# A transformer block on eight cores: the MoE router moved from attention to the V projection, LayerNorm's last step deferred, RoPE buffers separated

## The chip, the cores and the metric

The kernel runs on all eight cores of one Trainium2 chip. Each core works on one of the eight sequences of the batch (4096 tokens of 1024 features), with its own copy of all weights and no communication. The metric is the device time in microseconds (us) of the slowest core; lower is better.

## The reference

Per sequence `x` (4096 x 1024, float32), with `xn` its LayerNorm:

```python
xn = _layernorm(x, axis=-1)
x = x + attn(xn, wq, wk, wv, wo) + ffn(xn, router_w, wg_r, wu_r, wd_r, wg_s, wu_s, wd_s)
```

`attn` projects q, k and v (1024 x 1024 each), applies RoPE over the whole width of q and k, takes a softmax over all 4096 keys of `q k / 32` (one head of width 1024) and projects with `wo`. `ffn` is a mixture of experts without dropping: two shared experts (width 512) and sixteen routed ones (width 256), SiLU-gated. The router computes `softmax(xn @ router_w)` over 16 experts, keeps the two largest, divides them by their sum, and weights the routed experts with them (zero for the others); all sixteen experts are computed for all tokens.

## The kernel before, in words

The program is written out by hand for five instruction streams: PE ("T"), DVE ("V"), ACT ("S"), SP's DMA queue ("Y") and GpSimd's DMA queue ("G"). `Plan.op` appends an instruction to its engine's stream with the semaphore values it waits for; `replay` (line 98 is its wait, line 101 the instruction, so all instructions carry line 101 in the profile) emits the streams. Each stream runs strictly in the order in which it was written, so the order of the Python calls is the schedule. A `Buf` keeps the last writers and readers of a tile; `begin()` gives what a new writer has to wait for. `gload` issues loads on GpSimd's queue, which convert float32 to bf16 on the way and rotate over four semaphores (a fifth load waits for the first); `yd` issues on SP's queue over eight semaphores; `ad` on ACT's. `new_phase` makes every engine wait for everything before it.

The work has four stages, each over eight tiles of 512 tokens.

1. K stage (`phase_b1`), nine rounds `tt`, each with eight steps `j`. A round normalizes tile `tt` and, beside it, projects K of tile `tt-1`. `emit_ln(tt, s4)` handles 128 tokens at every even `j`: it loads `x` into one of two buffers `b_x` (SP), sums squares on ACT (`b_sq`) and the row on DVE, forms mean and variance in tiny DVE operations (`b_st`), takes Sqrt on ACT and the reciprocal on DVE, and writes the normalized rows `b_xntok` (DVE). `emit_trans` transposes four 128x128 blocks of it per step on PE through PSUM banks 0 and 1, with ACT copying each to `b_xnt`. The projection of step `j` is eight matmuls of 128x512; `rope_step` of step `j-1` follows: ACT copies the PSUM bank to `b_kraw`, PE swaps neighbouring rows with the matrix `pswapS`, DVE copies that to `b_kswp`, multiplies raw by the cosine table (`b_ct`) into `b_kt` and swapped by the sine table (`b_stl`), and adds into `Kfm`. The tables are loaded by SP, two buffers each, one step ahead. In a step the calls come in the order: LayerNorm (even `j`), table loads, projection, RoPE of the step before, transposes. The tile is also spilled to DRAM (`xn_sp`). Round 0 has no projection, round 8 no LayerNorm.
2. V stage (`phase_b2`): `wvT` is loaded in two halves of eight DMAs each, then GpSimd's queue converts all expert weights from float32 to bf16 in DRAM (`wgu_bf`, `wdr_bf`, 32 DMAs). Meanwhile PE projects V per 128 tokens in two halves of eight matmuls, ACT copies to `Vs`. The normalized tile is reloaded from `xn_sp` into one of two buffers `c_xnt`.
3. Attention (`phase_d`): per q tile of 512 tokens the router's matmuls (`d_rws`) for the whole tile, then the q projection with `rope_step` over eight steps, then four blocks of 128 queries: scores (64 matmuls against `Kfm`), exponentials on ACT, transposes of the probabilities, 64 matmuls with `Vs`, normalization into `Ot`, transposes, output projection (16 matmuls with `d_woTh`), two stores. After a block come the 14 tiny operations of the router's softmax and top 2 on DVE (`d_pe`, `d_msk`, `d_eq`, `d_r`, one exponential on ACT) and, one block later, `emit_combT`: a transposition of the 128x16 gates on PE and a copy on ACT (`d_cbt`). `qraw` and `qswp` are the two halves of one tile `d_sc2`, which is also `Ot`; all three go by the same `Buf`. `wqT` comes in eight groups of eight small DMAs, one group per step `j`.
4. FFN (`phase_f`): loads the gates of all tokens (`f_combT`, eight DMAs), shared weights by GpSimd and expert weights by SP; 16 routed and 2 shared experts per tile, accumulated in all eight PSUM banks.

## Time and profile before

| | us |
|---|---|
| median of the two timed runs | 4290.29 (4285.87 and 4294.71) |
| the profiled execution, whole | 4286.61 |
| its span on core 1, the slowest | 4285.1 |
| spans of the eight cores | 4270.1 to 4285.1 |
| PE busy in that span | 3502.5 (82%) |
| DVE, ACT, GpSimd busy | 1471.8, 609.2, 63.6 |
| mean granted clock of PE | 0.91 of full speed |

The profile is that of core 1. Times in it run from the first instruction. Granted clock 1.00 is 2.4 GHz, 0.50 is 1.2 GHz, and what lies between is a mean over a stretch. The stages end near 395 (K), 664 (V), 2470 (attention) and 4285 us (FFN). A line of the timeline gives start, duration, engine, operation with output and inputs, and in brackets how long the engine was idle before and what released it.

### The profile page before, as it was taken

How to read it: one execution, taken by the hardware profiler on the slowest of the kernel's cores; microseconds unless marked ns; L12 is line 12 of the kernel's file. 1: busy time of each engine (PE TensorE's matmuls, PEld its weight loads, DVE VectorE, ACT ScalarE, POOL GpSimd, SP SyncE). 2: the span in 40 equal slices, each digit the busy share in tenths (PEclk: the TensorE clock that was granted, in tenths of full speed). 3: DMA queues.
4: the chain of work that ended last, by engine and by line, in shares of the span. 5: the costliest groups of instructions: out<-in, count | busy, mean ns of one | idle time of the engine just before them, and what ended most of it. 6: DMA issues, size and time to landing. Idle time of an engine off the chain costs nothing.

```text
span 4285.1 us, 49633 instructions; the slowest of 8 cores (4270.1 to 4285.1 us)
## 1 busy us (share of the span) xinstructions
PE 3502.5 (82%) x15904; PEld 1519.9 (35%) x15904; DVE 1471.8 (34%) x3681; ACT 609.2 (14%) x1507; POOL 63.6 (1%) x126
## 2 busy tenths in 40 slices
PE   4665554878787878788787859999999999999999
PEld 1222221333333333333333324444444444444443
DVE  4664002434434343433434323232323232323231
ACT  3332111111111111111111101010101010101010
POOL 0000003000000000000000000000000000000000
PEclk8777777999899889888989879999999999999999
DMA  5456997010101010100000064444434343435242
GB/s 143 156 164 159 134 126 122 6 55 6 55 6 55 6 45 16 39 22 25 33 20 31 8 165 146 143 147 138 148 138 157 128 167 118 177 112 183 98 168 89
DMA packets 121452, 412.60 MB, mean 96 GB/s; under 512 B 22752, under 2 KB 33248, under 8 KB 98800
## 3 DMA queue, kind: packets, MB, share of 16 engines
q1 hardware_dynamic: 105808, 361.15, 25.1%
q0 software_dynamic: 14240, 39.89, 7.4%
q10 hardware_dynamic: 1152, 8.39, 0.5%
q8 instruction: 135, 2.21, 0.2%
q14 instruction: 117, 0.96, 0.1%
HBM read 415.57 MB, written 58.85 MB: 111 GB/s over the span
## 4 chain that ended last, share of the span: by engine, by line
PE 69%; DMA 13%; DVE 8%; issue 6%; ACT 4%; DVEq 0%; POOL 0%; SPq 0%; ACTq 0%; POOLq 0%
PE pb L101 69%; DMA wdr_bf<-wdr 6%; DMA f_wd<-wdr_bf 3%; DVE d_sc L101 2%; DMA b_x<-x 2%; ACT d_P L101 2%; DVE b_st L101 1%; DVE d_OT L101 1%; DMA f_xnt<-xn_sp 1%; ACT d_sc L101 1%; DVE d_qfm L101 1%; DMA f_wgu<-wgu_bf 1%; DVEq L98 0%; DMA d_stl<-stab 0%; DVE b_kswp L101 0%
## 5 line engine op out<-in xcount | busy, mean ns | idle before, releaser
L101 PE MATMUL pb<-f_xnt,f_wgu 128*128 128x512 bf16 x4096 | 907.2, 380 | 40.7 <-DMA f_xnt<-xn_sp 39.5
L101 PE MATMUL pb<-Vs,d_PT 128*128 128x512 bf16 x2048 | 553.3, 408 | 93.8 <-DVE d_PT L101 93.8
L101 PEld LDWEIGHTS pb<-f_xnt,f_wgu 128*128 128x128 bf16 x4096 | 391.9, 98 | 525.9 <-issue 72.1
L101 PE MATMUL pb<-f_wd,f_h 128*128 128x512 bf16 x2048 | 456.4, 380 | 36.2 <-DMA f_wd<-wdr_bf 21.7
L101 PE MATMUL pb<-Kfm,d_qfm 128*128 128x512 bf16 x2048 | 462.0, 388 | 12.0 <-ACT d_cbt L101 12.0
L101 DVE SCALAR_TENSOR_TENSOR f_uu<-pb,f_cb 128x512 bf16<-128x512 f32 x256 | 177.0, 691 | 574.7 <-PE pb L101 574.7
L101 DVE CAST d_PT<-pb 128x128 bf16<-128x128 f32 x1024 | 289.6, 291 | 235.2 <-PE pb L101 235.2
L101 ACT ACTIVATE f_sg<-pb 128x512 bf16<-128x512 f32 x256 | 152.8, 597 | 1309.5 <-PE pb L101 1228.3
L101 PEld LDWEIGHTS pb<-f_wd,f_h 128*128 128x128 bf16 x2048 | 193.2, 98 | 299.4 <-issue 84.7
L101 PEld LDWEIGHTS pb<-Kfm,d_qfm 128*128 128x128 bf16 x2048 | 202.2, 99 | 262.5 <-issue 34.9
L101 PEld LDWEIGHTS pb<-Vs,d_PT 128*128 128x128 bf16 x2048 | 172.2, 104 | 244.8 <-issue 130.8
L101 PE MATMUL pb<-identS,d_P 128*128 128x128 bf16 x1024 | 229.4, 229 | 22.9 <-ACT d_P L101 22.9
L101 DVE TENSOR_TENSOR f_acc<-pb,f_x 128x512 f32<-128x512 f32 x64 | 43.9, 687 | 529.9 <-PE pb L101 508.3
L101 PE MATMUL pb<-c_wvT,c_xnt 128*128 128x512 bf16 x512 | 128.7, 418 | 115.2 <-DMA c_xnt<-xn_sp 89.0
L101 ACT ACTIVATE d_P<-pb,d_nmp 128x512 bf16<-128x512 f32 x256 | 172.5, 685 | 316.7 <-PE pb L101 316.7
L101 PE MATMUL pb<-d_woTh,d_OT 128*128 128x512 bf16 x512 | 177.4, 522 | 17.5 <-DVE d_OT L101 17.5
L101 PE MATMUL pb<-b_xnt,b_wkT 128*128 128x512 bf16 x512 | 168.0, 490 | 4.1 <-ACT b_xnt L101 4.1
L101 PEld LDWEIGHTS pb<-identS,d_P 128*128 128x128 bf16 x1024 | 106.3, 104 | 164.0 <-issue 65.5
L101 PE MATMUL pb<-d_xnt,d_wqT 128*128 128x512 bf16 x512 | 132.9, 409 | 14.8 <-DMA d_wqT<-wqT 14.8
L101 DVE TENSOR_REDUCE d_la<-d_lp 128x1 f32<-128x8 f32 x32 | 5.2, 161 | 390.9 <-ACT d_P L101 390.9
L101 PE MATMUL pb<-d_sc,pswapS 128*128 128x512 bf16 x64 | 27.3, 427 | 118.0 <-ACT d_sc L101 118.0
L101 PE MATMUL pb<-f_xnt,f_wgs 128*128 128x512 bf16 x512 | 120.9, 379 | 0.0
(87 smaller groups left out, 2282.0 us busy)
## 6 DMA issues: line engine op xcount, KB each, us to landing
f_wgu<-wgu_bf SPq DMA_DIRECT2D x128, 1024.0 KB, 4.9
f_wd<-wdr_bf SPq DMA_DIRECT2D x128, 512.0 KB, 3.4
b_x<-x SPq DMA_DIRECT2D x32, 512.0 KB, 5.1
b_ct<-ctab SPq DMA_DIRECT2D x64, 256.0 KB, 3.0
b_stl<-stab SPq DMA_DIRECT2D x64, 256.0 KB, 3.6
wgu_bf<-wgu POOLq DMA_DIRECT2D x16, 1024.0 KB, 31.2
d_ct<-ctab SPq DMA_DIRECT2D x64, 256.0 KB, 2.7
d_stl<-stab SPq DMA_DIRECT2D x64, 256.0 KB, 2.9
```

What stands on the lines that cost most here:

```text
L101: inst = getattr(eng, meth)(*args, **kw)
```

## The change

- `emit_ln` no longer writes the normalized rows. It computes `1/std` and `-mean/std` into a pair `b_nbr` (two buffers), with one DVE operation fewer before Sqrt and one more after the reciprocal. A new function `emit_xn` writes `b_xntok = x * (1/std) + (-mean/std)`.
- In a step of the K stage the calls now come in the order: table loads, projection, RoPE of the step before, `emit_xn` for the 128 tokens of two steps ago (even `j` from 2), `emit_ln` (even `j`), transposes. The last `emit_xn` of a tile comes at `j` = 7, before the transposes.
- The router moves from `phase_d` to `phase_b2`: per 128 tokens eight matmuls 128x16 behind the two V halves, the same DVE chain and exponential, and two blocks later the transposition of the gates with a copy, now on DVE, into one tile `combT` for all tokens, stored once at the end of the stage.
- `wvT` and `wqT` are loaded in one DMA each, the router's weights with `wvT`. In the FFN one DMA loads the gates.
- In `phase_d`, `qraw`, `qswp` and `Ot` are three tiles with a `Buf` each.

```diff
@@ phase_b1, emit_ln @@
                 tv1 = P.op("V", "tensor_scalar", stt[4][:, :], stt[0][:, :],
-                           1.0 / D, None, ALU.mult,
-                           waits=bs4.begin() + bs0.rd(), inc="V")
-                tv2 = P.op("V", "tensor_sub", stt[4][:, :], stt[4][:, :],
-                           stt[3][:, :],
...
+                           1.0 / D, stt[3][:, :], ALU.mult, ALU.subtract,
...
+                tnb = P.op("V", "tensor_scalar", nbr[:, 0:1], stt[2][:, :],
+                           nbr[:, 1:2], -1.0, ALU.mult, ALU.mult,
+                           waits=[self.mark("V", trc)] + bs2.rd(), inc="V")
...
+        def emit_xn(tt, s4):
...
                 txn = P.op("V", "tensor_scalar", xn_tok[:, :], xb[:, :],
-                           stt[2][:, :], stt[5][:, :], ALU.subtract, ALU.mult,
...
+                           nbr[:, 1:2], nbr[:, 0:1], ALU.mult, ALU.add,
+                           waits=bxn.begin() + self._xn_w[p], inc="V")
@@ phase_b1, step j @@
             for j in range(NCH):
-                if cur is not None and j % 2 == 0:
-                    emit_ln(cur, j // 2)
                 if prv is not None:
...
+                if cur is not None and j >= 2 and j % 2 == 0:
+                    emit_xn(cur, j // 2 - 1)
+                if cur is not None and j % 2 == 0:
+                    emit_ln(cur, j // 2)
                 if cur is not None and j >= 2:
+                    if j == 7:
+                        emit_xn(cur, 3)
                     emit_trans(cur, tgrp)
@@ phase_b2 @@
-        tok_wv = [self.gload([(wvT[:, c * D + h * 512:c * D + h * 512 + 512],
...
+        tok_wv = self.gload([(wvT[:, :], self.wT_d["wvT"]),
+                             (rws[:, :], self.rw_d)])
...
+                bank = 2
+                trt = self.mm_group(
+                    bank, self.pb[bank][:, 0:NE],
+                    [(xnt[:, c * 512 + q0:c * 512 + q0 + 128],
+                      rws[:, c * NE:(c + 1) * NE]) for c in range(NCH)],
+                    waits=bxt.rd() + [tok_wv])
+                bxt.read(self.mark("T", trt))
+                if len(self._cb_pend) >= 2:
+                    self._emit_combT(*self._cb_pend.pop(0))
...
+        while self._cb_pend:
+            self._emit_combT(*self._cb_pend.pop(0))
+        self.tok_cbsp = self.yd(self.cbsp_d, combT[:16, :],
+                                waits=self.B("combT").rd())
@@ phase_d @@
+        qraw = self.sb("d_qraw", [128, 512], BF16)
+        qswp = self.sb("d_qswp", [128, 512], BF16)
...
+        Ot = self.sb("d_O", [128, D], BF16)
...
-        sc2 = self.sb("d_sc2", [128, D], BF16)
-        Ot = sc2
...
-        tok_wqj = [self.gload(
...
+        tok_wq = self.gload([(wqT[:, :], self.wT_d["wqT"])])
...
-            for s4 in range(4):
-                q0 = s4 * 128
-                trt = self.mm_group(
-                    s4, self.pb[s4][:, 0:NE],
...
-                        "d_sc2", "d_sc2", "d_ct%d" % pcs,
+                        "d_qraw", "d_qswp", "d_ct%d" % pcs,
...
-            if self._cb_pend:
-                emit_combT(*self._cb_pend.pop(0))
-                spill_cbt(qt - 1)
...
-                if len(self._cb_pend) >= 1:
-                    emit_combT(*self._cb_pend.pop(0))
...
@@ phase_f @@
-        t_cbt = [self.yd(combT[:16, tt * 512:tt * 512 + 512],
...
+        t_cb = self.yd(combT[:16, :], self.cbsp_d, waits=[self.tok_cbsp])
```

On ACT in the K stage, two steps (even, then odd) of a round stand like this before (`b_sq` is Square with its sum, `b_st` Sqrt, `b_kraw` the copy of K, `b_xnt` the copies of transposes):

```order
L101 ACTIVATE b_sq,b_st<-b_x 128x1024
L101 ACTIVATE b_st<-b_st 128x1
L101 CAST b_kraw<-pb 128x512
L101 CAST b_xnt<-pb 128x128 x4
L101 CAST b_kraw<-pb 128x512
L101 CAST b_xnt<-pb 128x128 x4
```

and like this now (`b_nbr` is Sqrt):

```order
L101 CAST b_kraw<-pb 128x512
L101 ACTIVATE b_sq,b_st<-b_x 128x1024
L101 ACTIVATE b_nbr<-b_st 128x1
L101 CAST b_xnt<-pb 128x128 x4
L101 CAST b_kraw<-pb 128x512
L101 CAST b_xnt<-pb 128x128 x4
```

The even step's copy of K has moved from behind Sqrt to ahead of Square, so that of the two only the copies of the transposes follow Sqrt.

On DVE the same two steps before (`b_st` are the LayerNorm's sums and small operations):

```order
L101 TENSOR_REDUCE b_st<-b_x 128x1
L101 TENSOR_SCALAR b_st<-b_st 128x1
L101 TENSOR_TENSOR b_st<-b_st 128x1
L101 TENSOR_SCALAR b_st<-b_st 128x1
L101 TENSOR_TENSOR b_st<-b_st 128x1
L101 TENSOR_SCALAR b_st<-b_st 128x1
L101 RECIPROCAL b_st<-b_st 128x1
L101 TENSOR_SCALAR b_xntok<-b_x,b_st 128x1024
L101 CAST b_kswp<-pb 128x512
```

and now:

```order
L101 TENSOR_TENSOR Kfm<-b_kt,b_kswp 128x512
L101 TENSOR_SCALAR b_xntok<-b_x,b_nbr 128x1024
L101 TENSOR_REDUCE b_st<-b_x 128x1
L101 TENSOR_SCALAR b_st<-b_st 128x1
L101 TENSOR_TENSOR b_st<-b_st 128x1
L101 TENSOR_SCALAR b_st<-b_st 128x1 x2
L101 RECIPROCAL b_nbr<-b_nbr 128x1
L101 TENSOR_SCALAR b_nbr<-b_st,b_nbr 128x1
L101 CAST b_kswp<-pb 128x512
```

The write of `b_xntok` has moved ahead of the sums: it is now that of the 128 tokens before, right behind a RoPE's last addition.

On PE at the passage from one q tile of attention to the next, before (`d_comb` is the transposition of the gates, `d_rws` the router, `d_sc` with `pswapS` the swap):

```order
L101 MATMUL pb<-d_woTh,d_OT 128x512 x16
L101 MATMUL pb<-identS,d_comb 16x128
L101 MATMUL pb<-d_rws,d_xnt 128x16 x32
L101 MATMUL pb<-d_xnt,d_wqT 128x512 x16
L101 MATMUL pb<-d_sc,pswapS 128x512
L101 MATMUL pb<-d_xnt,d_wqT 128x512 x8
```

and now:

```order
L101 MATMUL pb<-d_woTh,d_OT 128x512 x16
L101 MATMUL pb<-d_xnt,d_wqT 128x512 x16
L101 MATMUL pb<-d_qraw,pswapS 128x512
L101 MATMUL pb<-d_xnt,d_wqT 128x512 x8
L101 MATMUL pb<-d_qraw,pswapS 128x512
```

The gate transposition and the 32 router matmuls are gone from this place, and the swap reads a tile of its own.

## Rows read from the trace of the kernel before

**Rows 1.** Busy time per engine by stage: stretch, length, PE, PEld, DVE, ACT, POOL, PEclk, DMA share, GB/s.
```profile
49.00:374.00 325.00, 201.27 (x736) 79.55 (x735) 207.73 (x443) 116.00 (x362) 0.00 (x0) 0.76 0.51 156
374.00:395.00 21.00, 12.62 (x54) 4.63 (x51) 18.13 (x32) 4.10 (x7) 0.00 (x0) 0.94 0.52 151
...
722.10:2470.00 1747.90, 1399.16 (x6649) 622.19 (x6647) 695.11 (x2240) 239.93 (x697) 0.00 (x0) 0.90 0.08 26
...
2514.70:4285.00 1770.30, 1725.93 (x7806) 746.23 (x7806) 517.68 (x894) 192.34 (x321) 0.00 (x0) 1.00 0.40 142
```

**Rows 2.** Chain of waits, K stage: start us, us, what; two marks and one load.
```profile
94.60 5.89 PE pb L101 x17
...
213.38 4.14 DMA b_x<-x
...
322.33 6.37 PE pb L101 x17
```

**Rows 3.** Timeline, K stage, one loop: start, us, engine, operation [idle before <-releaser].
```profile
220.08 0.20 ACT L101 ACTIVATE b_st<-b_st 128x1 f32<-128x1 f32 x1 [1.32 <-DVE b_st L101]
...
220.90 0.38 PE L101 MATMUL pb<-b_kraw,pswapS 128*128 128x512 bf16 x1 [3.88 <-ACT b_kraw L101]
...
222.06 3.39 PE L101 MATMUL pb<-b_xnt,b_wkT 128*128 128x512 bf16 x8
...
222.69 0.68 DVE L101 TENSOR_TENSOR b_kswp<-b_kswp,b_stl 128x512 bf16<-128x512 bf16 x1
...
223.88 0.37 SPq L101 DMA_DIRECT2D b_x<-x  x1
```

**Rows 4.** DMA issues: queue, count, KB each, median us to landing.
```profile
b_x<-x SPq DMA_DIRECT2D x32, 512.0 KB, 5.1
...
d_stl<-stab SPq DMA_DIRECT2D x64, 256.0 KB, 2.9
...
b_wkT<-wkT POOLq DMA_DIRECT2D x1, 2048.0 KB, 18.8
...
d_woTh<-woT POOLq DMA_DIRECT2D x2, 1024.0 KB, 21.6
```

**Rows 5.** Timeline, end of the V stage.
```profile
619.90 16.20 PE L101 MATMUL pb<-c_wvT,c_xnt 128*128 128x512 bf16 x64 [15.01 <-DMA c_xnt<-xn_sp]
...
664.85 0.56 POOL L101 DMA_DIRECT2D d_rws<-rw  x1 [24.53 <-DMA wdr_bf<-wdr]
```

**Rows 6.** Timeline, attention: output projection of a tile, copy of the next q projection.
```profile
1124.48 6.13 PE L101 MATMUL pb<-d_woTh,d_OT 128*128 128x512 bf16 x16 [0.54 <-DVE d_OT L101]
...
1151.97 0.59 ACT L101 CAST d_sc<-pb 128x512 bf16<-128x512 f32 x1 [3.47 <-DVE d_qfm L101]
```

**Rows 7.** Timeline, last K round, ACT's copy of K.
```profile
388.48 0.59 ACT L101 CAST b_kraw<-pb 128x512 bf16<-128x512 f32 x1 [2.07 <-DVE b_kt L101]
```

**Rows 8.** Chain of waits, attention: the scores of a tile's first block and of a later one.
```profile
1166.16 16.19 PE pb L101 x65
...
1258.92 14.03 PE pb L101 x65
```

**Rows 9.** Timeline, attention: scores between two blocks of one tile.
```profile
1084.59 13.97 PE L101 MATMUL pb<-Kfm,d_qfm 128*128 128x512 bf16 x64 [0.49 <-ACT d_cbt L101]
```

**Rows 10.** Timeline, first tile of attention: first projections, first scores.
```profile
676.40 4.91 PE L101 MATMUL pb<-d_xnt,d_wqT 128*128 128x512 bf16 x16 [2.88 <-DMA d_wqT<-wqT]
...
722.11 16.32 PE L101 MATMUL pb<-Kfm,d_qfm 128*128 128x512 bf16 x64
```

**Rows 11.** Timeline, end of attention and start of the FFN.
```profile
2461.93 0.69 DVE L101 CAST d_at<-pb 128x512 bf16<-128x512 f32 x1 [1.92 <-PE pb L101]
...
2468.44 0.32 SPq L101 DMA_DIRECT2D comb_sp<-d_cbt  x1
...
2475.60 1.56 SPq L101 DMA_DIRECT2D f_wgu<-wgu_bf  x2
```

**Rows 12.** Timeline, K stage: last swap matmul of a round.
```profile
318.95 0.38 PE L101 MATMUL pb<-b_kraw,pswapS 128*128 128x512 bf16 x1 [1.29 <-ACT b_kraw L101]
```

More of the change, by code:

```diff
@@ L268, in phase_b1 @@
         stt = [self.sb("b_st%d" % i, [128, 1], F32) for i in range(6)]
+        nbr_b = [self.sb("b_nbr%d" % i, [128, 2], F32) for i in range(2)]
         xn_tok_b = [self.sb("b_xntok%d" % i, [128, D], BF16)
@@ new lines, in emit_ln @@
+                bs4.read(self.mark("S", trs))
+                bnb.wrote(self.mark("S", trs))
+                trc = P.op("V", "reciprocal", nbr[:, 1:2], nbr[:, 1:2],
+                           waits=[self.mark("S", trs)], inc="V")
+                bnb.wrote(self.mark("V", trc))
+                tnb = P.op("V", "tensor_scalar", nbr[:, 0:1], stt[2][:, :],
+                           nbr[:, 1:2], -1.0, ALU.mult, ALU.mult,
+                           waits=[self.mark("V", trc)] + bs2.rd(), inc="V")
@@ L330, in emit_ln @@
+                bs2.read(self.mark("V", tnb))
+                bnb.wrote(self.mark("V", tnb))
+                self._xn_w[s4 % 2] = [self.mark("V", tnb)]
+        def emit_xn(tt, s4):
+                p = s4 % 2
+                xb, bxb = x_sub[p], self.B("b_x%d" % p)
+                xn_tok, bxn = xn_tok_b[p], self.B("b_xntok%d" % p)
+                bnb, nbr = self.B("b_nbr%d" % p), nbr_b[p]
                 txn = P.op("V", "tensor_scalar", xn_tok[:, :], xb[:, :],
-                           stt[2][:, :], stt[5][:, :], ALU.subtract, ALU.mult,
@@ L476, in phase_b2, with _emit_combT @@
         self.tok_conv = [self.P.tok("dG%d" % i) for i in range(NGS)]
+        self._rt_v_last = None
+        self._cb_pend = []
+        def _emit_combT(kc, pcm, combT_=combT):
+            bcm = self.B("c_comb%d" % pcm)
+            tct = self.transpose(3, comb[pcm][:, :], waits=bcm.rd(),
+                                 out_parts=16)
+            bcm.read(self.mark("T", tct))
+            tcv = P.op("V", "tensor_copy",
+                       combT_[:16, kc * 128:kc * 128 + 128],
+                       self.pb[3][:16, 0:128], waits=self.pbf[3].rd(),
+                       inc="V")
+            self.bank_read(3, self.mark("V", tcv))
+            self.B("combT").wrote(self.mark("V", tcv))
+        self._emit_combT = _emit_combT
         for tt in range(self.NTT):
@@ new lines, in phase_b2, with vop @@
+                blg = self.B("c_lg")
+                tlg = P.op("V", "tensor_copy", lg[:, :], self.pb[bank][:, 0:NE],
+                           waits=self.pbf[bank].rd() + blg.begin(), inc="V")
+                self.bank_read(bank, self.mark("V", tlg))
+                blg.wrote(self.mark("V", tlg))
+                def vop(meth, *a, waits=(), **kw):
+                    return P.op("V", meth, *a,
+                                waits=list(waits) + [("@", "V", P.pos["V"] - 1,
+                                                      ("V", P.count["V"]))],
+                                inc="V", **kw)
@@ new lines, in phase_b2 @@
+                vop("reduce_max", r6[0][:, :], lg[:, :], AX.X, negate=True)
+                tnm = P.tok("V")
+                tex = P.op("S", "activation", pe[:, :], lg[:, :], AF.Exp,
+                           bias=r6[0][:, :], accum_out=r6[1][:, :],
+                           waits=[tnm, self._rt_v_last], inc="S")
+                blg.read(self.mark("S", tex))
+                vop("reciprocal", r6[1][:, :], r6[1][:, :], waits=[tex])
+                vop("tensor_scalar_mul", pe[:, :], pe[:, :], r6[1][:, :])
@@ L592, in phase_d @@
                 tldx = self._dxn_next
-            for s4 in range(4):
-                q0 = s4 * 128
-                trt = self.mm_group(
-                    s4, self.pb[s4][:, 0:NE],
-                    [(xnt[:, c * 512 + q0:c * 512 + q0 + 128],
-                      rws[:, c * NE:(c + 1) * NE]) for c in range(NCH)],
-                    waits=bxt.rd() + [tok_rws])
-                bxt.read(self.mark("T", trt))
-                tlg = P.op("V", "tensor_copy",
-                           lg4[:, s4 * NE:(s4 + 1) * NE],
-                           self.pb[s4][:, 0:NE],
-                           waits=self.pbf[s4].rd() + [self._rt_s_prev[s4]],
-                           inc="V")
-                self.bank_read(s4, self.mark("V", tlg))
             bqf = self.B("d_qfm")
@@ L626, in phase_d @@
                       xnt[:, c * 512:(c + 1) * 512]) for c in range(NCH)],
-                    waits=bxt.rd() + [tok_wqj[j]])
+                    waits=bxt.rd() + [tok_wq])
                 bxt.read(self.mark("T", tproj))
@@ L866, in phase_f @@
         self.bufs["f_onehot"].wrote(t_oh)
-        t_cbt = [self.yd(combT[:16, tt * 512:tt * 512 + 512],
-                         self.cbsp_d[:16, tt * 512:tt * 512 + 512],
-                         waits=[self.tok_cbsp[tt]])
-                 for tt in range(self.NTT)]
+        t_cb = self.yd(combT[:16, :], self.cbsp_d, waits=[self.tok_cbsp])
+        self.bufs["f_combT"].wrote(t_cb)
         prs = []
```

148 lines of the change are left out of this document (49 added, 99 removed).

## The prediction

> **What bounds the kernel now.** I read the stages first: busy time and granted clock of each stretch [rows 1]. In the last 1770 us (FFN) PE is busy 97% at full clock, and the change leaves their instructions alone: nothing is won there. The K stage (LayerNorm and K projection, 49 to 374) has PE at 62% and clock 0.76, attention (722 to 2470) PE at 80% and clock 0.90. In these and in the V stage between them I then asked which wait ends last, in the chain of waits and in the timeline of single instructions.
>
> K stage: seven rounds of 45.5 us each (two marks, the first projections of a round, five rounds apart) [rows 2]. PE needs 29 us of a round; the rest is one loop: the x load is issued at 213.38 and takes 4.14 [rows 2]; Square and the row sum start, Sqrt comes at 220.08, the copy of K out of PSUM (b_kraw) stands right behind it on ACT, the swap matmul follows at 220.90 after PE sat idle for 3.88, the second table multiply runs from 222.69 to 223.37, which frees the sine table, so SP gets past the table loads to the next x load at 223.88 [rows 3]. PE's projections lie beside this loop. It spans two steps of j; with the median landing of 5.1 us [rows 4] and the 2.5 from there to Sqrt it is 0.5 + 5.1 + 2.5 + 0.8 + 2.5 = 11.4 us.
>
> V stage: PE's last tile ends at 636.1, and the stage only when the last conversion lands: POOL goes on at 664.85, released by wdr_bf after 24.53 us [rows 5].
>
> Attention: each of the eight q tiles begins with a projection in which copy follows copy after 3.47 + 0.59 = 4.06 us, released by the last RoPE add on d_qfm [rows 6]: the raw and the swapped halves share one Buf, so the next copy waits for the whole RoPE. From the end of the output projection (1124.48 + 6.13 = 1130.6) to the first score matmul at 1166.16 [rows 8] pass 35.6 us.
>
> **The change part by part.**
>
> *Separate d_qraw and d_qswp.* The next copy then waits only for the first multiply. The last K round, which has no LayerNorm in it, shows just this chain: 2.07 + 0.59 = 2.66 us a step, released by b_kt [rows 7]. PE fits in: eight warm matmuls are 8/64 of 14.03 [rows 8], 1.8 us, the swap 0.2. After the change a q tile goes: two projections 3.6, seven steps of 2.66 = 18.6, last swap 0.2, and 0.3 for the first table, which SP asks for only behind the output stores: 22.7 us, 12.9 less than 35.6 (the gate transposition and the router matmuls that stand there now go with it). The scores then start on a warm PE: the first block of a tile takes 16.19 us where a later one takes 14.03 [rows 8], over the seven tiles about 1.8 more. I believe that because in the last K round the clock is 0.94 at these steps [rows 1].
>
> *Router out of attention.* Twice more per tile, between blocks, the scores wait 0.49 us for the copy of the transposed gates [rows 9], with the transposition 0.7: 1.4 us per tile. The 14 small DVE operations run there while PE computes scores; they cost nothing now and their going brings nothing. So 12.9 + 1.8 + 1.4 = 16.1 us per tile, seven tiles: -112. The first tile has its 1.4 and its own start (below).
>
> *Router into the V stage.* Per 128 tokens come 8 narrow matmuls and a DVE chain; today's last one, transposition and copy included, fills the time from 2462.62 to 2468.44, 5.8 us [rows 11]. So DVE paces a tile at up to 23 us, where PE takes 16.20 and then waits 15.01 for the next c_xnt [rows 5]. Each load goes out when the tile two before is done, so the last tile comes some 12 us later and ends near 655 to 660. What hides this is the conversions' 664, a cover of about 5 us; gone, it costs up to 10. One large wvT load instead of sixteen may give 4 back. I take +2, nearer the cover than the overrun (-4 to +10).
>
> *One wqT load instead of 64.* Now the first slice admits PE at 676.40 [rows 10], 12 us after the stage begins. One load lands as a whole: the like load b_wkT took 18.8, and woT (21.6) stands directly behind it [rows 4]. If the tables slip through between them: 683.7 + 3.6 + 18.6 + 0.2 = 706 for the first score instead of 722.11 [rows 10], -16; if they come only when woT is done (664.9 + 18.8 + 21.6 = 705.3), eight steps later is 726.6, +4.5. No row is nearer to either, so I take the middle, -6.
>
> The Trainium skill (Perfetto Trace Analysis, DMA Optimizations) says that larger transfers use the memory better, and also that splitting lets some of the work start sooner. The rows side with the second here, 12 against 18.8 us to the first matmul. From the table in DMA: Bandwidth & Descriptors (Bandwidth) an estimate for these 4 MB is 10 to 12 us, by which the sum would be some 6 us better; no run here shows that rate, and the 18.8 measured decides.
>
> *End of attention, start of FFN.* The last router chain goes: the store of d_at (cast at 2461.93 + 0.69) now ends the stage in place of the gate store at 2468.44 [rows 11]: -5.5. Eight gate loads become one, so the FFN weights, first issued at 2475.60 [rows 11], go out up to 4.4 us sooner; they compete with POOL's weights, so between -8 and 0: -4.
>
> *LayerNorm split.* One tiny DVE operation goes, and the normalized tile is formed one loop later, right before its transposes. On ACT the K copy moves ahead of Square and Sqrt, but the copies of the transposes move behind them; on SP the x load now stands behind the tables of its own step. So the loop closes differently: x load 5.1, Sqrt 2.4, a pair of copies and transposes 0.7 (swap and four transposes take 220.90 to 222.06 [rows 3]), then the odd step's projection P, until now beside the loop, 0.1, from swap to the end of the second multiply 2.5, SP 0.5: 11.3 + P. P is 1.8 on a warm PE; after an idle time like the one that opens here it was 3.39 [rows 3]. A loop is then 13.1 or 14.7 us instead of 11.4. Behind the waiting Square and Sqrt stand the transposes' copies, behind these PE's projection: PE waits for x with them.
> A round: swap(0) comes 8.7 us after the last swap of the round before (318.95 [rows 12] to the mark 322.33 is 3.4, two projections 5.3), and 0.9 later than now because the last normalized tile stands behind a RoPE; x(1) lands 2.5 + 0.5 + 5.1 after that; two loops; then 2.4 + 0.7 + P + 0.1 to swap(6) and 2.7 to swap(7). With P slow that is 56.4 us, with P fast 51.6; x landing in 4.2 instead of 5.1 takes 2.7 off. Against 45.5: +3.4 to +10.9. The nearest row is the slow projection, so I take P slow, and 4.7 us for landing, between the two: 55.2, +9.7, times seven = +68. Bounds: -8 (32 chains shorter by 0.26 us, if the new loop is hidden after all) and +98 (both projections of a loop slow, 14 a round).
>
> **Sum**: 68 + 2 - 112 - 1.4 - 6 - 5.5 - 4 = -59 us on an execution of 4286.6 us: 4228. The median of the runs is 3.7 us above that execution, so I forecast 4231 us, 1.4% less.
>
> **Rivals.**
> 1. *The K loop lengthens less*: fast P and early landing, +24 instead of +68: 4187 us. For it: clock and landing vary. Against: PE idles longer in the new loop than before today's slow projection.
> 2. *The K stage does not suffer*: the later normalized tile hides beside RoPE, as one expects who sees only DVE's work shrink (-8): 4155 us. Against: ACT works in order, and the copies stand behind Sqrt.
> 3. *The clock stays low through the K rounds* (+98) and the router overruns the V stage (+10): 4269 us. For it: clock 0.76 there already.
> 4. *On the other side, slower*: attention's step stays at 4.06 us because a table, not the copy, ends it. The tables of step j+2 are asked for only after the multiplies of step j, so landings of about 7.5 us would do it. Then a tile gains 16.1 - 7 x 1.4 = 6.3, seven 44, and the K stage's +68 is no longer paid: 4299 us. It decides from a step of about 3.9 us. For it: SP issues these loads late. Against: the median landing is 2.9 [rows 4], and the last K round kept 2.66 with the same loads.
>
> **How the numbers follow.** Forecast 0.55, rivals 0.22, 0.06, 0.12, 0.05. About 2% (86 us) can be told from no change: under 4204 counts as faster. Rival 2, most of rival 1 and the lower edge of the forecast lie there: 0.32. Above 4376 lies no case worked out: 0.02 for what I did not see; the rest, 0.66, is within 2%. The range 4176 to 4270 takes in rivals 1 and 3 and leaves out 2 and 4.
>
> **What would show it.** Right: K rounds of 52 to 57 us, PE's transposes waiting for DVE's b_xntok and ACT's copies behind Sqrt; copies in the q projection 2.66 us apart, some 23 us from output projection to first score; the V stage still ended by wdr_bf. Wrong: K rounds near 45 us; steps of 4 us in attention, released by d_stl or d_ct; DVE's router chain or c_xnt ending the V stage.

## The result and the profile after

The changed kernel takes 4267.6 us (median of 11 runs) where the kernel before takes 4294.0 (10 runs): a ratio of 0.993, 95% interval 0.9915 to 0.9946. That is 0.7% faster, within the 2% that count as no change; 4231 was forecast. Some executions are disturbed (the cores of one die run at a lower clock); ratios and the medians of the experiments below leave them out, and by that measure after stands at 4260 and before, beside the different experiments, at 4293 to 4300.

The profiled execution of after took 4267.7 us, its slowest core (core 7) spans 4266.1. By stage, in the columns of [rows 1] (cut at the end of the K stage, the end of the conversions, the first scores, the end of attention, and in the FFN):

```profile
49.00:474.00 425.00, 217.16 (x790) 84.45 (x788) 229.34 (x473) 117.17 (x368) 0.49 (x1) 0.71 0.40 128
474.00:741.00 267.00, 142.07 (x800) 64.43 (x800) 102.22 (x512) 48.21 (x129) 16.34 (x34) 0.76 0.98 135
741.00:792.80 51.80, 19.64 (x72) 7.36 (x73) 16.27 (x28) 4.69 (x8) 1.63 (x3) 0.73 0.85 184
792.80:2452.00 1659.20, 1392.30 (x6393) 619.49 (x6391) 595.00 (x1766) 217.55 (x600) 0.00 (x0) 0.89 0.09 28
2495.70:4266.00 1770.30, 1722.94 (x7774) 744.67 (x7773) 516.37 (x892) 189.87 (x318) 0.00 (x0) 0.99 0.40 142
```

The K stage was 49 to 395 and has grown to 474 with much the same PE work (busy for 213.9 us before, 217.2 now); attention from the first scores on was 1748 and is 1659. Marks of the two profiled cores (core 1 before, core 7 after), taken from their timelines, give the account:

| stretch (profiled core) | before | after | change | forecast |
|---|---|---|---|---|
| start to the first load of the V stage | 395.9 | 472.7 | +76.8 | +68 |
| V stage, to the first instruction of attention | 268.6 | 268.3 | -0.2 | +2 |
| start of attention to the first scores | 57.7 | 51.8 | -5.9 | -6 |
| seven tiles, first scores of the first to those of the last | 1553.7 | 1471.2 | -82.5 | -112 |
| from there to the end | 2009.3 | 2002.1 | -7.2 | -1.4 - 5.5 - 4 |
| sum | 4285.1 | 4266.1 | -19.0 | -59 |

(Seven times 16.1 us stand for the seven distances; the 1.4 us of the one tile left over fall behind the last tile's first scores.) Two lines hold nearly the whole miss of 40 us: attention gained 30 less than forecast, and the K stage lost 9 more. In the mean over the eight cores the same marks give +78, +1, -6, -92 and -12, together -31.5 us, close to the 33 us between the medians of 4293 and 4260.

*K stage.* One turn of its loop in after, two steps from one Square to the next (timeline, columns as in [rows 3]):

```profile
247.86 1.06 ACT L101 ACTIVATE b_sq<-b_x 128x1024 bf16<-128x1024 f32 x1 [5.18 <-DMA b_x<-x]
...
250.29 0.20 ACT L101 ACTIVATE b_nbr<-b_st 128x1 f32<-128x1 f32 x1 [1.28 <-DVE b_st L101]
...
250.79 0.43 PE L101 MATMUL pb<-identS,b_xntok 128*128 128x128 bf16 x2 [3.46 <-ACT b_xnt L101]
...
251.02 3.24 PE L101 MATMUL pb<-b_xnt,b_wkT 128*128 128x512 bf16 x8
...
254.10 0.38 PE L101 MATMUL pb<-b_kraw,pswapS 128*128 128x512 bf16 x1
...
255.79 0.68 DVE L101 TENSOR_TENSOR b_kswp<-b_kswp,b_stl 128x512 bf16<-128x512 bf16 x1
...
256.98 0.37 SPq L101 DMA_DIRECT2D b_x<-x  x1
...
261.69 1.06 ACT L101 ACTIVATE b_sq<-b_x 128x1024 bf16<-128x1024 f32 x1 [5.15 <-DMA b_x<-x]
```

Read it from Sqrt on: it releases the copies and transposes, behind them the odd step's projection takes 3.24 us, then the swap, the table multiply that frees the tables, the x load behind them, and 4.71 us later Square. From Square at 247.86 to Square at 261.69 are 13.83 us, all of it in one chain. This is one of the shortest turns: the two middle turns of a round, where x is waited for, take 14.7 us in the mean of seven rounds and eight cores (11.7 before).

*Attention, a tile's start* (timeline of PE, core 1, then busy time of the same microseconds):

```profile
1198.82 0.38 PE L101 MATMUL pb<-d_qraw,pswapS 128*128 128x512 bf16 x1 [0.56 <-ACT d_qraw L101]
1201.48 0.59 PE L101 MATMUL pb<-d_qraw,pswapS 128*128 128x512 bf16 x1 [2.28 <-ACT d_qraw L101]
1201.86 16.72 PE L101 MATMUL pb<-Kfm,d_qfm 128*128 128x512 bf16 x64
```

```profile
1196.00:1198.50 2.50, 2.10 (x9) 0.81 (x9) 2.21 (x4) 0.43 (x2) 0.00 (x0) 1.00 0.66 198
1198.50:1201.00 2.50, 0.38 (x1) 0.10 (x1) 2.16 (x5) 0.43 (x2) 0.00 (x0) 0.92 0.78 229
1201.00:1203.50 2.50, 2.02 (x5) 0.74 (x6) 1.95 (x5) 0.34 (x1) 0.00 (x0) 0.50 0.86 261
```

The steps are 2.66 us apart, as forecast (1198.82 to 1201.48). But ahead of the last swap PE has nothing else to do and stands still for 2.28 us, and from there on the granted clock is 0.50, the lower of its two levels: the scores that were to start warm start cold, and this block takes 16.72 us. It is not so in every tile: behind the same pause 14 of 56 first blocks (tiles two to eight, eight cores) run at 1.00 and take 14.0 us, the other 42 take 15.1 to 18.3. What decides between them is open.

*End of attention.* The rows that answer to [rows 11]:

```profile
2449.54 0.69 DVE L101 CAST d_at<-pb 128x512 bf16<-128x512 f32 x1 [2.02 <-PE pb L101]
...
2453.34 0.89 SPq L101 DMA_DIRECT2D f_wgu<-wgu_bf  x2
...
2486.64 5.00 PE L101 MATMUL pb<-f_xnt,f_wgu 128*128 128x512 bf16 x16 [28.14 <-DMA f_xnt<-xn_sp]
...
2509.47 8.97 PE L101 MATMUL pb<-f_xnt,f_wgu 128*128 128x512 bf16 x32 [6.18 <-DMA f_wgu<-wgu_bf]
```

From the last cast to the FFN's first weight load pass 3.8 us in place of 13.7, so 9.9 were gained, where 9.5 had been put down. PE's first FFN matmul even comes 16.2 us nearer to the last tile's scores (222.6 us behind their start, 238.8 before, [rows 1] for its 2514.7), but 6.18 go at once into a wait for f_wgu, and 7.2 are left at the end.

### The profile page after: what moved, and what is told of

The parts are those of the page before. It is cut to its first block, busy times and chain, and to the rows that moved or that the text cites. A ratio compares the mean times of both kernels' runs of the same rounds, so it can differ in the third digit from the quotient of the medians.

```text
span 4266.1 us, 49377 instructions; the slowest of 8 cores (4227.2 to 4266.1 us)
## 1 busy us (share of the span) xinstructions
PE 3515.1 (82%) x15904; PEld 1528.8 (36%) x15904; DVE 1476.0 (35%) x3713; ACT 594.8 (14%) x1475; POOL 22.5 (1%) x48
## 4 chain that ended last, share of the span: by engine, by line
PE 70%; DMA 15%; DVE 6%; issue 5%; ACT 3%; SPq 0%; DVEq 0%; ACTq 0%; POOL 0%; POOLq 0%
PE pb L101 70%; DMA wdr_bf<-wdr 6%; DMA b_x<-x 3%; DMA f_wd<-wdr_bf 2%; ACT d_P L101 2%; DMA d_stl<-stab 1%; DVE b_st L101 1%; DVE d_OT L101 1%; DMA d_ct<-ctab 1%; DMA f_xnt<-xn_sp 1%; DVE d_qfm L101 1%; DVE d_O L101 1%; DMA c_rws<-rw 1%; DVE b_kswp L101 1%; DMA f_wgu<-wgu_bf 1%
## 5 line engine op out<-in xcount | busy, mean ns | idle before, releaser
L101 PE MATMUL pb<-Vs,d_PT 128*128 128x512 bf16 x2048 | 562.9, 414 | 92.2 <-DVE d_PT L101 92.2
L101 PE MATMUL pb<-identS,b_xntok 128*128 128x128 bf16 x256 | 50.0, 259 | 219.3 <-ACT b_xnt L101 113.5
```

Of the source, the lines that this page charges most:

```text
L101: inst = getattr(eng, meth)(*args, **kw)
```

## The experiments

Thirteen kernels were run, in four groups. The time of the K stage is given as the start of the V stage's first load, a mean over the eight cores (before 391.9 us, after 470.3); that of attention as the mean distance of a tile's first scores to the next tile's, over seven tiles and eight cores (before 221.93 us, after 208.77), with the gap from the output projection to the scores (35.84 and 23.55) and the length of a tile's first score block (15.79 and 15.35; the others 14.0).

### One part of the change at a time

*before_ln_only* and *after_ln_undone*: `phase_b1` of the one kernel in the other. The edit is the two `phase_b1` parts of the change, put into before, and taken back in after.

> The changed kernel with the K stage of the kernel before (LayerNorm at the head of the step, normalized tile at once). Theory A, the longer K stage (rounds of 56 us instead of 45.5, stage some 78 us longer) comes from the LayerNorm edit alone and is repaid nowhere: rounds of 45.5 us again, time 4268 - 78 = 4190 us, ratio to before 0.976. Rival B, the slow projections and late x loads come with the rest of the change too, or part of the 78 us is given back in later stages: rounds above 50 us or a time above 4220.

Measured: 4182 us, ratio to before 0.9736 (0.9714 to 0.9758), K stage 390.5, the last five rounds of the profiled core 45.2 to 45.7 (the first two, 51.0 and 47.9, are longer, as they are in before with 49.8 and 46.9).

> The kernel before with nothing but the new K stage. Theory A: rounds of 56 us, time 4294 + 78 = 4372 us, ratio 1.018; attention as before, 222 us a tile. Rival B: under 4340.

Measured: 4370 us, ratio 1.0165 (1.0136 to 1.0194), K stage 471.9, tiles 220.8. Theory A in both: the LayerNorm edit costs 77 us added to before and 78 taken from after, and no later stage pays anything back. Without it the rest of the change gains 2.6%.

*after_q_shared*:

```diff
-        qraw = self.sb("d_qraw", [128, 512], BF16)
-        qswp = self.sb("d_qswp", [128, 512], BF16)
...
-        Ot = self.sb("d_O", [128, D], BF16)
+        sc2 = self.sb("d_sc2", [128, D], BF16)
+        Ot = sc2
+        qraw = sc2[:, 0:512]
+        qswp = sc2[:, 512:1024]
```

> The changed kernel with the raw and swapped q halves and the attention output in one shared tile again. Theory A, the separate tiles bring nearly all of the 12 to 13 us that an attention tile gains: steps of 4.06 us again, a tile 9.8 to 13 us longer, eight of them +78 to +103, time 4346 to 4370 us, ratio 1.012 to 1.018. Rival B, half of the tile's gain comes from the router's leaving: +40 to +50, 4310 us, ratio 1.004.

Measured: 4346 us, ratio 1.0119 (1.0091 to 1.0146): 86 us above after. Tiles 218.65, gap 33.04. Theory A, at its lower edge: the separate tiles bring 10 of the 13 us that a tile gains.

*before_router_only*: the kernel before with phase_b2 and phase_f of after (wvT still in sixteen loads), and the router taken out of phase_d.

> The kernel before with only the router moved to the V stage and its gates in one tile. Theory A: attention tiles 1.4 us shorter (222 to 220.6), its end 5 us and the FFN start up to 4 us earlier, V stage still ended by the conversions: 4294 - 10 - 1 - 5 - 4 = 4274 us, ratio 0.995. Rival B, the router's leaving is worth half of an attention tile's gain (6 us a tile): 4245 us, ratio 0.989. Rival C, the router overruns the V stage by 10 us: 4284 us, ratio 0.998, and the stage is then ended by DVE's chain or a c_xnt load.

Measured: 4260 us, ratio 0.9908 (0.9879 to 0.9938); tiles 218.41, gap 32.93, first block 15.8. Between A and B: a tile gains 3.5 us, 2.9 of them in the gap (the router's matmuls and the transposition of the gates stood there). The start of attention is 660.4 on average (658.5 before): the conversions still end the V stage.

*undone_wq_split*: after_ln_undone with wqT in 64 loads.

```diff
-        tok_wq = self.gload([(wqT[:, :], self.wT_d["wqT"])])
+        tok_wqj = [self.gload(
+            [(wqT[:, c * D + j * 128:c * D + j * 128 + 128],
+              self.wT_d["wqT"][:, c * D + j * 128:c * D + j * 128 + 128])
+             for c in range(NCH)]) for j in range(NCH)]
```

> The changed kernel with the LayerNorm of before and the wqT load cut into 64 again; against 4182 us of the same kernel with one load. Theory A, the single load holds back the first tile's start (PE waits 35.7 us for d_wqT and the sine table 33.7 us in the profile of after): with slices the first projection starts some 10 us sooner and the first scores 3 to 10 us sooner, time 4172 to 4179 us. Rival B, one load is worth the 6 us put down for it: 4188 us. Rival C, the tables behind woT set the start in both: 4182 within 3.

Measured: 4192 us, ratio to before 0.9751 (0.9723 to 0.9779), where the same kernel with one load has 4182 and 0.9736 (0.9714 to 0.9758): the intervals overlap. PE's and DVE's timeline at the start of attention, which begins at 669 on the profiled core:

```profile
680.46 4.94 PE L101 MATMUL pb<-d_xnt,d_wqT 128*128 128x512 bf16 x16 [25.14 <-DMA d_wqT<-wqT]
...
698.29 3.57 PE L101 MATMUL pb<-d_xnt,d_wqT 128*128 128x512 bf16 x8 [6.80 <-DMA d_wqT<-wqT]
...
717.89 0.69 DVE L101 TENSOR_TENSOR d_qfm<-d_qraw,d_ct 128x512 bf16<-128x512 bf16 x1 [6.72 <-DMA d_ct<-ctab]
...
719.40 0.58 PE L101 MATMUL pb<-d_qraw,pswapS 128*128 128x512 bf16 x1 [7.38 <-ACT d_qraw L101]
```

PE starts 11 us after the stage does (22 with one load: 763.06 against 740.93 in after), and then waits for a later slice and a table. In the mean over the eight cores the first projection comes 12.5 us after the stage's start (21.0 in after_ln_undone), the first scores 50.9 us after it (51.6). So neither A nor B is shown: cut or whole, the load leads to the same first scores. The 10 us of the medians do not come from this place; this execution of the kernel already began attention 6.5 us later, 5 of them in the V stage, which the edit leaves alone. The Trainium skill (Perfetto Trace Analysis, DMA Optimizations) says that splitting may let some of the work start sooner; so it does here, and the first scores come no sooner for it.

### Which of the two LayerNorm edits costs

The edit does two things: LayerNorm's load, statistics and Sqrt move behind the step's projection and RoPE, and the normalized tile is formed a turn later. Each was undone by itself.

*after_ln_early*:

```diff
             for j in range(NCH):
+                if cur is not None and j % 2 == 0:
+                    emit_ln(cur, j // 2)
                 if prv is not None:
...
-                if cur is not None and j % 2 == 0:
-                    emit_ln(cur, j // 2)
```

> The changed kernel with only the place of LayerNorm's load, statistics and Sqrt moved back to the head of the step, ahead of the projection and RoPE; the normalized tile is still formed a loop later. Theory A, the place costs (on ACT the copies of the transposes behind Sqrt, on SP the x load behind the step's tables, and so the odd step's projection in the loop): the projection leaves the loop, rounds of 45 to 48 us, time 4182 to 4210 us. Rival B, the deferred normalized tile costs: rounds stay at 56 us, 4268 us.

*after_xn_at_once*:

```diff
-                if cur is not None and j >= 2 and j % 2 == 0:
-                    emit_xn(cur, j // 2 - 1)
                 if cur is not None and j % 2 == 0:
                     emit_ln(cur, j // 2)
+                    emit_xn(cur, j // 2)
...
-                    if j == 7:
-                        emit_xn(cur, 3)
```

> The changed kernel with the normalized tile formed at once behind the statistics; the place of LayerNorm behind the projection and RoPE is kept. Theory A, the place costs: rounds stay at 55 to 57 us, time 4268 us within 15. Rival B, the deferral costs: rounds of 45 to 48 us, time about 4190 us.

Measured: 4264 us each (one run of the first, six of the second, ratio there 0.9945, 0.9889 to 1.0001), K stage 465.9 and 471.7. In the first, theory A missed (4182 to 4210) and its rival nearly came (4268 and rounds of 56 us; measured rounds of 55.2 in the mean); in the second theory A came. Taken alone, the first says that the deferral costs, the second that the place does. Each costs nearly all by itself: undoing either edit alone brings next to nothing, only undoing both does. after_ln_early shows why (timeline, one turn):

```profile
282.26 0.20 ACT L101 ACTIVATE b_nbr<-b_st 128x1 f32<-128x1 f32 x1 [2.13 <-DVE b_st L101]
...
283.12 0.59 PE L101 MATMUL pb<-b_kraw,pswapS 128*128 128x512 bf16 x1 [3.99 <-ACT b_kraw L101]
...
286.15 0.81 DVE L101 TENSOR_SCALAR b_xntok<-b_x,b_nbr 128x1024 bf16<-128x1024 f32 x1
...
287.21 0.37 PE L101 MATMUL pb<-identS,b_xntok 128*128 128x128 bf16 x2 [3.50 <-DVE b_xntok L101]
...
288.20 3.62 PE L101 MATMUL pb<-b_xnt,b_wkT 128*128 128x512 bf16 x8
...
294.37 0.42 DVE L101 TENSOR_TENSOR Kfm<-b_kt,b_kswp 128x512 bf16<-128x512 bf16 x1
...
294.71 1.21 DVE L101 TENSOR_REDUCE b_st<-b_x 128x1 f32<-128x1024 f32 x1
...
297.12 0.20 ACT L101 ACTIVATE b_nbr<-b_st 128x1 f32<-128x1 f32 x1 [2.38 <-DVE b_st L101]
```

From Sqrt to Sqrt 14.86 us (14.6 in the mean of such turns), without a wait for x. The deferred tile stands on DVE behind a RoPE, the transposes wait for it, and PE, which works in order, holds the odd projection behind them; the next statistics then stand behind the RoPE of that projection. In after there are thus two loops through the same projection, one over SP and the x load, one over DVE.

*after_x_pool* takes the first away:

```diff
-                ldx = self.yd(xb[:, :], self.x_d[t0:t0 + 128, :],
-                              waits=bxb.begin())
+                ldx = self.gload([(xb[:, :], self.x_d[t0:t0 + 128, :])],
+                                 waits=bxb.begin())
```

> The changed kernel with its x loads issued from POOL's queue, which has nothing else in this stage, in place of SP's, where they stand behind the tables of the step. Theory A, the loop of 13.8 us closes through the x load (0.5 from the last table multiply to its issue and 4.7 to its landing): without them it closes over ACT alone, from Square over Sqrt (2.4), transposes and projection (3.8), the first table multiply (1.6) and a copy (0.6) = 8.4 us, four of them 33.6 and the end of the round some 4, so rounds of 35 to 41 us, time 4268 - 8 x 15 to 21 = 4100 to 4150 us. Rival B, the loop closes over something else (PE's slow projections, DVE): rounds above 50 us, time above 4220.

Measured: 4231 us, ratio 0.9858 (0.9816 to 0.9901), K stage 433.7, rounds of 51.0 to 52.4. Theory A had rounds of 35 to 41: it left DVE out. The second loop, now alone:

```profile
265.18 0.20 ACT L101 ACTIVATE b_nbr<-b_st 128x1 f32<-128x1 f32 x1 [5.11 <-DVE b_st L101]
...
265.91 3.26 PE L101 MATMUL pb<-b_xnt,b_wkT 128*128 128x512 bf16 x8
...
269.01 0.38 PE L101 MATMUL pb<-b_kraw,pswapS 128*128 128x512 bf16 x1
...
274.78 0.81 DVE L101 TENSOR_SCALAR b_xntok<-b_x,b_nbr 128x1024 bf16<-128x1024 f32 x1
275.50 1.21 DVE L101 TENSOR_REDUCE b_st<-b_x 128x1 f32<-128x1024 f32 x1
...
277.91 0.20 ACT L101 ACTIVATE b_nbr<-b_st 128x1 f32<-128x1 f32 x1 [5.41 <-DVE b_st L101]
```

12.73 us from Sqrt to Sqrt, no DMA among the releasers: projection, two RoPE steps on DVE (269.01 to 274.78), the normalized tile, the next chunk's row sum. The x load was the last of two nearly equal waits. These two turns differ by 1.1 us; in the mean over rounds and cores it is 1.7 (14.7 against 13.1).

*after_warm* asks whether the slow projection really lies in the loop:

```diff
+        def warm(n):
+            for _ in range(n):
+                P.op("T", "matmul", self.pb[7][:, :], self.ident[:, :],
+                     wkT[:, 0:512], start=True, stop=True,
+                     waits=[tok_wk] + self.B("identS").rd())
...
+                if hot and c % 4 in (0, 2):
+                    warm(10)
```

> The changed kernel with idle matmuls in the K stage: in the even steps ten matmuls of identity on wkT, into a PSUM bank that nobody reads, ahead of the first and of the third transpose, where PE waits 3.5 us each time for b_xntok and for ACT's copies; nothing else of the order moves. Theory A, the odd step's projection takes 3.2 to 3.6 us in place of 1.9 on account of the halved clock, and it lies in the loop: with PE kept at work it takes 1.9, a loop 12.3 us instead of 13.8, a round 56.6 - 3 or 4 x 1.5 = 50.5 to 52 us, time 4268 - 8 x 4.6 to 6 = 4220 to 4231 us, ratio 0.983 to 0.985. Rival B, the slow projection is not in the loop, or the clock stays halved: rounds of 56 us or more, 4268 us or above.

Measured: 4247 us, ratio 0.9885 (0.9866 to 0.9904), 13 below after; K stage 450.2, 20 us shorter than in after.

```profile
246.84 2.32 PE L101 MATMUL pb<-b_wkT,identS 128*128 128x512 bf16 x10
...
250.97 1.89 PE L101 MATMUL pb<-b_xnt,b_wkT 128*128 128x512 bf16 x8
```

The projection takes 1.89 us where it took 3.24, and the granted clock of the stage (49 to 474) rises from 0.71 to 0.88. So the halved clock does lie in the loop. It costs 20 us of the stage, not the 37 to 48 expected; of the profiled core's 48 projections that stand alone four still take over 3 us (21 in after). From Sqrt to the odd step's swap matmul 4.07 us pass in after and 3.07 here, in the mean over the cores: 1.0 us a turn where 1.5 was put down. Three such stretches in each of seven rounds are the 20 us.

### The pause ahead of the scores

*after_swap_late* puts the last RoPE step of a tile behind the first 12 score matmuls:

```diff
-            qfm_w[pend[0]] = self.rope_step(*pend[1:], dst_w=wq0)
+            last = pend
...
                     for j in range(NCH):
+                        if s4 == 0 and hf == 0 and j == 3:
+                            qfm_w[last[0]] = self.rope_step(*last[1:],
+                                                            dst_w=wq0)
```

> The changed kernel in which, in attention, the last RoPE step of a tile (copy, swap matmul, table multiplies) is put behind the first 12 score matmuls, which need only the slices of q that are ready, so that PE doesn't stand still for 2.3 us ahead of the scores. Theory A, that pause is what halves the clock of the first score block (granted clock 1.00 in the projection steps, 0.50 from the pause on): the first blocks take 14.0 us instead of 15.3 on average and the scores start 2.3 to 2.7 us sooner: 3.6 to 4.2 us a tile, eight tiles -29 to -34, time 4235 to 4240 us, ratio 0.986. Rival B, the clock falls on account of the short pauses of the projection steps: first blocks still 15 to 16 us, -2.3 to -2.7 a tile, about -20, 4248 us. Rival C, the swap waits in PE's queue as long as before: no gain, 4268 us.

Measured: 4231 us (two runs), 29 below after. Tiles 204.30, gap 20.65, first block 14.35 (with the swap's own matmul in it). PE's timeline at the same place as above, core 2, and its clock:

```profile
1202.24 0.38 PE L101 MATMUL pb<-d_qraw,pswapS 128*128 128x512 bf16 x1 [0.56 <-ACT d_qraw L101]
1202.46 2.75 PE L101 MATMUL pb<-Kfm,d_qfm 128*128 128x512 bf16 x12
1205.36 0.38 PE L101 MATMUL pb<-d_qraw,pswapS 128*128 128x512 bf16 x1
1205.57 11.38 PE L101 MATMUL pb<-Kfm,d_qfm 128*128 128x512 bf16 x51
```

```profile
1204.00:1206.50 2.50, 2.35 (x12) 0.94 (x11) 2.16 (x4) 0.58 (x1) 0.00 (x0) 1.00 0.97 293
1206.50:1209.00 2.50, 2.50 (x13) 1.11 (x12) 1.72 (x4) 0.00 (x0) 0.00 (x0) 1.00 0.57 223
```

The wait of 2.28 us is gone and the clock stays at 1.00 through the same projection steps with the same pauses of 0.56. Theory A: it was the one pause ahead of the scores behind which the clock fell. Without it the clock is 1.00 over the first blocks in the mean of all cores (0.91 in after), and 47 of 56 take 14.2 us.

### Versions that the runs point to

*undone_x_pool_swap* joins three of these edits: the LayerNorm of before, the x load on POOL's queue, the last RoPE step late.

> The changed kernel with the LayerNorm of before, the x loads on POOL's queue and the last RoPE step behind the first score matmuls: what the runs so far point to. Theory A: without the x load's 5.6 us in it, the K loop of before (11.4 us) closes over DVE, from the row sum over Sqrt and the normalized tile (3.5) through two RoPE steps (5.1 to 5.5): about 9 us, rounds of 38 to 41 us; 8 x 5 to 7 us off 4182, and 32 to 37 for the swap as measured: 4085 to 4115 us, ratio to before 0.952 to 0.959. Rival B, the loop of before does not close over the x load: rounds of 45 us, 4145 to 4150 us.

Measured: 4148 us, ratio 0.9653 (0.9625 to 0.9682); K stage 381.3, rounds 43.1 to 44.4, tiles 204.8. Nearly rival B: the loop of the kernel before loses 1.5 us a round with the x load, no more. Its timeline:

```profile
232.00 0.20 ACT L101 ACTIVATE b_st<-b_st 128x1 f32<-128x1 f32 x1 [4.98 <-DVE b_st L101]
...
234.29 3.62 PE L101 MATMUL pb<-b_xnt,b_wkT 128*128 128x512 bf16 x8
...
237.70 0.63 PE L101 MATMUL pb<-b_kraw,pswapS 128*128 128x512 bf16 x1
...
243.66 0.20 ACT L101 ACTIVATE b_st<-b_st 128x1 f32<-128x1 f32 x1 [2.64 <-DVE b_st L101]
```

11.66 us, and here too a slow projection is part of it.

*best_tables_pool*: the same, with attention's tables issued by POOL.

> The same as undone_x_pool_swap, and attention's tables on POOL's queue too, where they don't stand behind the output stores. Theory A, the first steps of a tile wait 0.9 to 2 us for these tables: another 1 to 2 us a tile, -8 to -16 against undone_x_pool_swap. Rival B, POOL issues a load more slowly than SP and the steps grow past 2.66 us: slower by 8 us or more.

Measured: 4161 us (two runs), 13 above undone_x_pool_swap; tiles 206.9. As slow as rival B has it, but for the smaller part by its way:

```profile
1117.39 0.54 POOL L101 DMA_DIRECT2D d_ct<-ctab  x1 [1.91 <-DMA d_stl<-stab]
1117.51 0.69 DVE L101 TENSOR_TENSOR d_qswp<-d_qswp,d_stl 128x512 bf16<-128x512 bf16 x1 [0.68 <-DMA d_stl<-stab]
...
1133.55 0.69 DVE L101 TENSOR_TENSOR d_qfm<-d_qraw,d_ct 128x512 bf16<-128x512 bf16 x1 [2.19 <-DMA d_ct<-ctab]
...
1136.46 7.93 PE L101 MATMUL pb<-Kfm,d_qfm 128*128 128x512 bf16 x36 [2.51 <-DVE d_qfm L101]
```

The queue's next load waits until an earlier one has landed (the program gives POOL's loads four semaphores in turn, SP's eight), and DVE waits for the table. Two steps of this tile grow to 3.0 and 3.8 us (copies at 1113.87, 1116.92 and 1120.68). In the mean the gap even shrinks by 0.7 us (20.99 to 20.27), because the first two steps no longer wait for their tables: that much of theory A came. The loss lies in the first score block, 16.5 us in place of 14.6. The late RoPE step stands there; in the rows above it waits 2.19 us for its table, and the scores wait for its slice of q: 1.6 us a tile in the mean (0.3 in undone_x_pool_swap), with the granted clock of the block at 0.97 in place of 1.00.

*best_warm*: undone_x_pool_swap and, in the even K steps, twelve idle matmuls ahead of the swap.

```diff
+                    if cur is not None and j % 2 == 0 and j >= 2:
+                        warm(12)
                     if pend is not None:
                         self.rope_step(*pend, tbuf=(kt1, self.B("b_kt1")))
```

> undone_x_pool_swap (LayerNorm of before, x loads on POOL's queue, last RoPE step behind the first score matmuls) with twelve idle matmuls ahead of the swap of the even K steps, where PE waits 3 to 4 us for ACT. Theory A, there too the loop (11.66 us, Sqrt at 232.00 and 243.66) closes over the slow projection (3.6 us at 234.29): warm it takes 1.9, loop 10.0, rounds 43.7 - 4 x 1.6 = 37 to 38 us, time 4151 - 8 x 6 = 4100 to 4110 us, ratio to before 0.954 to 0.957. Rival B, the loop closes over ACT and DVE alone, or the extra matmuls delay the swap: 4151 us or above.

Measured: 4114 us, ratio to before 0.9568 (0.9555 to 0.9582). The K stage ends at 348.2, rounds are 38.4 to 40.1 us, and its row in the view by stage has the clock at 0.91 (0.76 in [rows 1]) and PE busy for 231 of 304 us:

```profile
49.00:353.00 304.00, 230.99 (x1044) 98.94 (x1042) 225.06 (x474) 118.95 (x370) 16.25 (x31) 0.91 0.62 183
```

This version beats both kernels: 4.3% below before, 3.4% below after (4114 to 4260).

## Why the prediction fell short

The direction and the signs of all large terms were right, and each cost came in the stage where it was put; 4268 lies inside the range, at its upper edge, and the gain is about half of the 59 us forecast (26 us between the medians of all runs, 33 by the medians of 4293 and 4260). The step that failed is in the attention term: "the scores then start on a warm PE" did not come true, and two smaller terms beside it and one of the K stage were mis-sized. Term by term:

- *K stage, LayerNorm split: +68 forecast, +77 measured.* The loop and its parts stood as written, with P slow (three projections of every round, 21 in all, take 3.1 to 3.6 us on the profiled core). What was mis-sized is the landing: "4.7 us for landing, between the two". The three loads of a round that lie in the path take 5.26 us from issue to Square in the mean of seven rounds (4.63 to 8.08); that is 1.7 us a round, 12 in seven, a little more than the whole miss. Missing from the working altogether was the second loop, over DVE. It changed nothing in the sum, because it is 1.7 us a turn shorter, but the prediction put the cost mainly on the order on ACT and SP, and the runs show that the deferred tile alone costs nearly the same. The lower bound of -8 rested on "one tiny DVE operation goes", 0.26 us a chain: one goes ahead of Sqrt, one comes behind the reciprocal, and from Square to Sqrt only 0.05 us are saved (median 2.43 against 2.48).
- *V stage: +2 forecast, -0.2 measured.* The conversions still end it; on the profiled core the store of the gates is issued at 727.8 and lands 10.5 us later, 2.6 us ahead of the end at 740.9 (the cover was put at 5 us).
- *Seven tiles: -112 forecast, -92 as a mean over the cores, -82 on the profiled one.* Of 16.1 us a tile, 13.2 came. The gap shrank by 12.3 of 12.9: the step of 2.66 was right, but the first two steps of a tile take 4.04 and 3.20 us, because DVE waits 1.3 us a tile for tables where 0.3 was put down. The warm first scores brought 0.4 of 1.8. This is the failed step, believed "because in the last K round the clock is 0.94 at these steps": that row speaks of the steps, not of the pause between the last of them and the scores. The pause was in the prediction's own sum ("last swap 0.2" behind a step of 2.66, in which no projection is left to fill PE), and what the clock does there was not asked. after_swap_late takes 4.5 us a tile off: 2.9 in the gap, which the prediction had counted as part of the tile, 1.0 in the first block and the rest in the blocks behind. The waits for the gates between blocks went as forecast and more, 1.7 us a tile for 1.4. But in all kernels without the router in attention the product with V takes 17.4 to 17.6 us a block, where the two with it take 17.2 and 17.3, at a granted clock of 0.88 to 0.89 in place of 0.90, and the output projection 5.6 in place of 5.5: in after 1.3 us a tile go back, and 0.4 are left. Why the clock is lower there is open.
- *The other 10 us of the profiled core* are three tiles, first scores at 1620, 1835 and 2050, that take 214 to 216 us on core 7 where the tiles ahead of them take 206 to 208; core 6 has 217 and 219 at the same time. Some of their score blocks run at a lower clock (16 to 18 us in place of 14.0). For the first two tiles the trace shows a level of its own: from 1762 to 1921 us the granted clock of cores 6 and 7 is 0.81 where it was 1.00 (0.81 over the stretch 1890 to 1905, in which PE is busy for 14.5 of 15 us), while the six other cores reach 1.00. Since a run is as long as its slowest core, this counts in the time. What sets it off is open: no run was made for it.
- *Start of attention -6, its end and the FFN start -10.9*: -5.9 and -7.2 on the profiled cores. The -6 is the middle of two cases, and that it came so exactly is luck; what it came from is the shorter steps and the router's leaving, since one load and 64 lead to the same first scores (undone_wq_split). The aside on 4 MB in 10 to 12 us does not come to the 6 us that it names: by the prediction's own second sum the first scores would stand at 664.9 + 11 + 21.3 (eight steps of 2.66) = 697, some 19 us better than with -6. In after the 2 MB of wqT alone took 21.5 us to land.

Of the rivals, none came. Rival 3 has nearly the measured time (4269), but neither of its two costs: the K stage lost 77 us and not 98, and the router did not overrun the V stage. Rival 4's mechanism (a table that ends the step) is real, but small: in after it holds up the first two steps of a tile, with landings of 3.4 and 3.7 us in the median (2.7 and 2.9 before), still short of the 7.5 put down for it.

## What to carry to other kernels

When a stage runs in a loop over several engines, write down every loop through the instruction that has moved, not only the one that ends last now: here two loops of 14.7 and 13.1 us ran through the same projection, and neither undoing one edit nor removing one wait gave more than a part. An instruction moved "to where it doesn't disturb" on one engine drags with it what stands behind it on all in-order engines; here the copies behind Sqrt held PE's projection. And a pause of PE right ahead of long work could cost twice here, once as a wait and once in the clock of what followed: filling it with work that is ready (the scores of finished slices) was worth 29 us, and idle matmuls in the waits of the K stage were worth 34.

## What the runs showed that was not expected

- Idle matmuls that compute nothing made the best kernel 34 us faster (4148 to 4114): twelve of them took PE's clock in the K stage to 0.91, and of the 48 projections that stand alone on its slowest core none takes more than 2.92 us, 46 of them at most 2.04 (without the idle matmuls, in undone_x_pool_swap, 16 take 3.1 us or more, and the stage's clock is 0.78).
- Behind a pause of 2.28 us the granted clock went from 1.00 to 0.50, while pauses of 0.56 us every 2.66 us left it at 1.00; the first score block then took 15 to 18 us in place of 14.0. In 14 of 56 tiles the same pause left the clock at 1.00.
- Cutting a 2 MB weight load into 64 made PE start 8.5 us earlier in the mean and brought the first scores no sooner (50.9 against 51.6 us behind the start of attention).
- Parts of the change measured one by one (+77, -86, -33; the cut of wqT shows nothing clear of noise) add up to -42 us, while the whole gave -33 by the same medians. Each has an interval of some 10 us on either side, so it is not shown that the parts disturb one another.
